# Adding the output bias by accumulating DMAs in device memory instead of by matmuls, and one more high half on ScalarE in every second quad

### What is the reference?

```python
x = x + attention(layernorm(x), ctx, ctx, wq, wk, wv, wo)      # this x is x1 below

W_in_sim  = quantize_w8(W_in, axis=0)
W_out_sim = quantize_w8(W_out, axis=1)
x_sim = quantize_a16(layernorm(x))         # round(x * 32767 / amax) * amax / 32767
hidden = gelu(x_sim @ W_in_sim + b_in)
hidden_sim = quantize_a16(hidden)          # one amax over all of hidden
x = x + (hidden_sim @ W_out_sim + b_out)
```

### What does the change do?

The scratch for x1 gets a row of 4 KB for each partition and quad. During attention GpSimd issues one accumulating DMA for each quad, once the stores of both of its pairs have landed; it adds b_out, broadcast over the 4 batch rows, to x1 in device memory. The steady steps of GpSimd's loop issue those of quads 0 to 26, the other five follow its last attention work. The bias matmuls and GpSimd's preparation of the bias rows go. In each second quad the high half of slice 4 moves from VectorE to ScalarE. The semaphore counts are adapted to that.

```diff
-HIGH_ON_ACT = (1, 3, 5, 6, 7)
+HIGH_ON_ACT = ((1, 3, 5, 6, 7), (1, 3, 4, 5, 6, 7))
+HIGHS = sum(len(v) for v in HIGH_ON_ACT)
...
-                sp.dma_start(x1_v[p], x1[p % 2].rearrange("p b d -> p (b d)")).then_inc(s_x1_st[p % 2], 16)
+                sp.dma_start(x1_dram[p // 2, :, p % 2 * 2 * D:(p % 2 + 1) * 2 * D], x1[p % 2].rearrange("p b d -> p (b d)")).then_inc(s_x1_st[p % 2], 16)
...
-                sp.dma_start(yq[m].rearrange("p (n k) -> p n k", n=2), rows(x1_q, q)).then_inc(s_x1_ld[m], 16)
+                sp.dma_start(yq[m], rows(x1_dram, q)).then_inc(s_x1_ld[m], 16)
...
             sp.wait_ge(S["b_max"], QUADS * FC // 2)
+            sp.wait_ge(s_bias, 16 * QUADS)
             load_x1(0, 0)
...
-                                                    stop=False, skip_group_check=True)
-                    if f == FC - 1:
-                        pe.wait_ge(S["bias_ready"], 1)
-                        for j in range(2):
-                            last = nc.tensor.matmul(bank[m * 2 + j][:, :].rearrange("p (b d) -> p b d", b=2), y_rows, bias_rows.unsqueeze(1).broadcast_to([P, 2, D]),
-                                                    start=False, stop=True, skip_group_check=True)
+                                                    stop=f == FC - 1 and s == 1, skip_group_check=True)
                     last.then_inc(S["c_f"], 1)
...
                 high(q, 3)
+                if 4 in HIGH_ON_ACT[m]:
+                    high(q, 4)
                 if more:
                     to_int(q + 1, 1 - m, 0)
...
+            def add_bias(q):
+                if q == 0:
+                    pool.wait_ge(S["b_out_in"], 16)
+                for m in range(2):
+                    pool.wait_ge(s_x1_st[m], 16 * (q + 1))
+                nc.gpsimd.dma_start(x1_dram[q].rearrange("l (n d) -> l n d", n=4), b_out_sb[:, :].unsqueeze(1).broadcast_to([P, 4, D]),
+                                    accum_op=ALU.add).then_inc(s_bias, 16)
...
                 if active(t, 3):
                     take_shift(t - 3)
+                q = (t - 9) // 2
+                if t % 2 == 0 and 0 <= q < QUADS - 5:
+                    add_bias(q)
...
             scale_both(PAIRS - 1)
-            pool.wait_ge(S["xm_ready"], 1)
...
-            nc.gpsimd.tensor_scalar(y_rows, y_rows, y_col[:, 0:1], None, ALU.mult).then_inc(S["bias_ready"], 1)
+            for q in range(QUADS - 5, QUADS):
+                add_bias(q)
...
-            V.reciprocal(y_inv, y_scale).then_inc(S["y_inverse"], 1)
...
-                    if f + 1 < FC and f + 1 not in HIGH_ON_ACT:
+                    if f + 1 < FC and f + 1 not in HIGH_ON_ACT[m]:
                         high(f + 1)
```

More of the change, by code:

```diff
@@ L40 @@
 C_TURN = C_HD + HD
-C_ROW = C_TURN + 1
-C_ALL = C_ROW + 6
+C_ALL = C_TURN + 1
 W_UP = 64.0
@@ L85, in constants @@
     table[:, C_TURN] = np.where(t % NF == 0, Q_DOWN, -Q_DOWN)
-    for k in range(9):
-        table[k, C_ROW + k % 3] = 1.0
-        table[k, C_ROW + 3 + k // 3] = 1.0
     return table.astype(np.float32), inv16
@@ L105, in xattn_ffn_kernel @@
     x_v = x.rearrange("(n b) l d -> n l b d", b=2)
-    x1_v = x1_dram
-    x1_q = x1_dram.rearrange("(q n) l k -> q l n k", n=2)
     out_q = out
@@ L130, in xattn_ffn_kernel @@
         kept = store_x[:, 1024:(QUADS + 1) * 1024].rearrange("p (q f t) -> p q f t", q=QUADS, f=FC - SAVED)
[L131 to L139, removed]
         b_in_sb = sb("b_in_sb", [P, FC], F32)
@@ L151, in xattn_ffn_kernel @@
         one = sb("one", [P, 12], F32)
-        y_inv = one[:, 10:11]
         x_amax, wo_top, x_up, h_amax, h_up, y_scale, wo_topr, wo_part, xm_part, hm_part = [
@@ L240, in xattn_ffn_kernel @@
             xi_done xhi_done xlo_done b_mm b_gelu b_max hmax_part hmax_all h_scale c_hq c_hi_act
-            c_hi_dve c_lo c_f c_out y_inverse bias_chain bias_ready kp_done kf_out k_done w2_done
+            c_hi_dve c_lo c_f c_out  kp_done kf_out k_done w2_done
             rsum_chain mt_zero half_ready center w_mean w_centred w_in_i w_in_staged w_out_scaled
@@ L247, in xattn_ffn_kernel @@
         s_t_in = sem("s_t_in")
+        s_bias = sem("s_bias")
         s_xt_in = sem("s_xt_in")
@@ L270, in active, with act_high, dve_high @@
             return 0 <= t - lagged < PAIRS
-        act_high = lambda q, f: q * len(HIGH_ON_ACT) + (HIGH_ON_ACT.index(f) + 1)
-        dve_high = lambda q, f: q * (FC - len(HIGH_ON_ACT)) + (f + 1 - sum(g < f for g in HIGH_ON_ACT))
+        def act_high(pairs, m, f):
+            return pairs * HIGHS + (m * len(HIGH_ON_ACT[0]) + HIGH_ON_ACT[m].index(f) + 1)
+        def dve_high(pairs, m, f):
+            return pairs * (2 * FC - HIGHS) + (m * (FC - len(HIGH_ON_ACT[0])) + f + 1 - sum(g < f for g in HIGH_ON_ACT[m]))
         block = ctx.enter_context(nc.Block())
@@ L624, in _, with output @@
             keep_warm(0, 10, inv16)
-            def output(q, m):
+            def output(q, m, pairs):
                 wait(pe, S["c_out"], (q - 1) * 2)
                 for f in range(FC):
-                    if f in HIGH_ON_ACT:
-                        wait(pe, S["c_hi_act"], act_high(q, f))
+                    if f in HIGH_ON_ACT[m]:
+                        wait(pe, S["c_hi_act"], act_high(pairs, m, f))
                     else:
-                        wait(pe, S["c_hi_dve"], dve_high(q, f))
+                        wait(pe, S["c_hi_dve"], dve_high(pairs, m, f))
                     for s in range(2):
@@ L638, in output @@
                                                     wout16[:, f, :], start=f == 0 and s == 0 and k % 2 == 0,
-                                                    stop=False, skip_group_check=True)
-                    if f == FC - 1:
-                        pe.wait_ge(S["bias_ready"], 1)
-                        for j in range(2):
-                            last = nc.tensor.matmul(bank[m * 2 + j][:, :].rearrange("p (b d) -> p b d", b=2), y_rows, bias_rows.unsqueeze(1).broadcast_to([P, 2, D]),
-                                                    start=False, stop=True, skip_group_check=True)
+                                                    stop=f == FC - 1 and s == 1, skip_group_check=True)
                     last.then_inc(S["c_f"], 1)
-            output(0, 0)
-            output(1, 1)
+            output(0, 0, 0)
+            output(1, 1, 0)
             with pe.Fori(1, QUADS // 2) as i:
-                output(i * 2, 0)
-                output(i * 2 + 1, 1)
+                output(i * 2, 0, i)
+                output(i * 2 + 1, 1, i)
         @block.scalar
@@ L1426, in _, with round_h @@
             then(V.tensor_scalar(y_scale, y_scale, 1.0 / INT16, None, ALU.mult))
-            V.reciprocal(y_inv, y_scale).then_inc(S["y_inverse"], 1)
-            def round_h(q, m, has_output=True):
+            def round_h(q, m, pairs, has_output=True):
                 def high(f):
@@ L1437, in rest @@
                 def rest(f):
-                    if f in HIGH_ON_ACT:
-                        dve.wait_ge(S["c_hi_act"], act_high(q, f))
+                    if f in HIGH_ON_ACT[m]:
+                        wait(dve, S["c_hi_act"], act_high(pairs, m, f))
                     else:
-                        dve.wait_ge(S["c_hi_dve"], dve_high(q, f))
+                        wait(dve, S["c_hi_dve"], dve_high(pairs, m, f))
                     V.scalar_tensor_tensor(gbuf[:, 1, f, :], hq[:, f, :], wout_rel[:, f:f + 1], gbuf[:, 0, f, :],
@@ L1458, in finish @@
                                        ALU.mult, ALU.add).then_inc(S["c_out"], 1)
-            round_h(0, 0, False)
-            round_h(1, 1)
+            round_h(0, 0, 0, False)
+            round_h(1, 1, 0)
             with dve.Fori(1, QUADS // 2) as i:
-                round_h(i * 2, 0)
-                round_h(i * 2 + 1, 1)
+                round_h(i * 2, 0, i)
+                round_h(i * 2 + 1, 1, i)
             for j in range(2):
@@ L1505 @@
     args.append(nc.dram_tensor("out_0", (shape[0] // 4, P, 4 * shape[2]), _mybir.dt.float32, kind="ExternalOutput").ap())
-    args.append(nc.dram_tensor("x1_scratch", (shape[0] // 2, P, 2 * shape[2]), _mybir.dt.float32, kind="Internal").ap())
+    args.append(nc.dram_tensor("x1_scratch", (shape[0] // 4, P, 4 * shape[2]), _mybir.dt.float32, kind="Internal").ap())
     args.append(nc.dram_tensor("hidden_scratch", (shape[0] // 4, P, SAVED * 4 * P), _mybir.dt.float32, kind="Internal").ap())
```

### What does the profiler show before the change?

How to read it: one execution, slowest core, us unless ns; L and a number is a source line. 1 busy time by engine, 2 the same in 40 slices (tenths; PEclk the granted TensorE clock), 3 DMA queues, 4 the chain that set the end, 5 groups by cost and what they waited for, 6 DMA issues and landing times.

```text
span 1081.1 us, 29028 instructions
## 1 busy us (share of the span) xinstructions
PE 1056.0 (98%) x9358; PEld 780.6 (72%) x9358; DVE 968.9 (90%) x2790; ACT 937.4 (87%) x1698; POOL 504.6 (47%) x674
## 2 busy tenths in 40 slices
PE   7899999999999999999998899999998999999998
PEld 5688888888888888888886344444444888888886
DVE  3788888888888889888898899999997999999998
ACT  4699999998888888888888688888888999999996
POOL 4688888888888888888887300000000000000000
PEclk9999999999999999999999999999999999999999
DMA  7333445334434333333331498999999899999995
GB/s 227 91 119 119 119 121 142 123 119 126 122 111 131 119 119 118 119 119 119 118 119 50 144 333 304 303 297 303 304 303 363 319 344 336 349 335 347 340 344 198
DMA packets 141425, 222.59 MB, mean 206 GB/s; under 512 B 72320, under 2 KB 92160, under 8 KB 137216
## 3 DMA queue, kind: packets, MB, share of 16 engines
q1 hardware_dynamic: 140224, 220.12, 61.7%
q10 hardware_dynamic: 1088, 1.05, 0.3%
HBM read 121.00 MB, written 83.89 MB: 190 GB/s over the span
## 4 chain that ended last, share of the span: by engine, by line
PE 73%; DVE 12%; issue 9%; ACT 2%; DMA 1%; DVEq 1%; POOL 1%; ACTq 0%; POOLq 0%
PE bank L606 20%; PE bank L437 8%; PE bank L450 7%; PE bank L512 7%; PE bank L488 7%; DVE arena L1442 7%; PE bank L462 6%; PE bank L500 5%; PE bank L474 5%; PE bank L527 5%; DVE arena L1435 2%; DVE arena L1457 1%; PE bank L637 1%; ACT arena L900 1%; DMA arena<-in_ctx_turned 1%
## 5 line engine op out<-in xcount | busy, mean ns | idle before, releaser
L637 PE MATMUL bank<-wout,arena 128*128 128x256 f16 x2048 | 235.5, 273 | 2.9 <-DVE arena L1435 0.9
L637 PEld LDWEIGHTS bank<-wout,arena 128*128 128x128 f16 x2048 | 195.6, 98 | 44.5 <-DVE arena L1442 13.2
L606 PE MATMUL bank<-arena,win 128*128 128x512 f16 x1024 | 221.3, 379 | 1.0 <-DVE arena L1393 0.9
L606 PEld LDWEIGHTS bank<-arena,win 128*128 128x128 f16 x1024 | 100.0, 98 | 122.4 <-issue 1.4
L1442 DVE SCALAR_TENSOR_TENSOR arena<-arena,wout_rel 128x512 f16<-128x512 int16 x256 | 183.1, 746 | 3.8 <-ACT arena L900 1.3
L857 ACT ACTIVATE arena<-bank,b_in_sb,z_scale 128x512 f32<-128x512 f32 x192 | 146.9, 777 | 15.1 <-PE bank L606 10.1
L723 ACT ACTIVATE arena<-arena 32x128 f32<-32x128 f32 x256 | 78.6, 307 | 50.7 <-DVE arena L1172 48.4
L657 ACT ACTIVATE arena<-bank 128x512 f32<-128x512 f32 (+1 forms) x196 | 115.2, 590 | 8.0 <-PE bank L437 4.6
L657 ACT ACTIVATE arena<-arena 128x512 f16<-128x512 f32 x192 | 112.9, 618 | 3.8 <-DMA arena<-in_ctx_turned 3.2
L893 ACT ACTIVATE arena<-arena,one 128x1536 int16<-128x1536 f32 x64 | 100.2, 1568 | 18.3 <-DVE arena L1442 15.4
L1407 DVE TENSOR_REDUCE hmax<-arena 128x1 f32<-128x1024 f32 x96 | 111.3, 1211 | 2.9 <-ACT arena L857 2.9
(11 more groups left out here) (125 smaller groups left out, 2074.4 us busy)
## 6 DMA issues: line engine op xcount, KB each, us to landing
hidden_scratch<-arena SPq DMA_DIRECT2D x32, 1536.0 KB, 5.6
arena<-hidden_scratch SPq DMA_DIRECT2D x64, 768.0 KB, 6.8
arena<-in_ctx_turned SPq DMA_DIRECT2D x64, 256.0 KB, 2.6
arena<-in_x_turned SPq DMA_DIRECT2D x64, 256.0 KB, 2.8
arena<-in_x SPq DMA_DIRECT2D x64, 256.0 KB, 3.8
x_scratch<-arena SPq DMA_DIRECT2D x64, 256.0 KB, 3.6
arena<-x_scratch SPq DMA_DIRECT2D x32, 512.0 KB, 5.9
out<-arena SPq DMA_DIRECT2D x32, 512.0 KB, 3.8
```

The source lines that it names most:

```text
L606: last = nc.tensor.matmul(bank[f][:, :].rearrange("p (n t) -> p n t", n=4), win16[:, f, c, :], xt[q % 3][:, s, :, c, :], start=s == 0 and ...
L637: last = nc.tensor.matmul(bank[m * 2 + k // 2][:, k % 2 * D:(k % 2 + 1) * D], gbuf[:, s, f, k * P:(k + 1) * P], wout16[:, f, :], start=f = ...
```

### What were the times without the change?

| what | value |
|---|---|
| median of 3 runs | 1082.83 us |
| the profiled execution, own time | 1082.9 us |
| its span in the trace | 1081.1 us |
| TensorE busy | 1056.0 us (98%) |
| VectorE busy | 968.9 us (90%) |
| ScalarE busy | 937.4 us (87%) |
| GpSimd busy | 504.6 us (47%) |

### What was predicted before the run?

VectorE was read as pacing the output stretch (222.0 of 225 us busy); in attention TensorE was busy 528.5 of 530. About -4 us in output and 0.5 us cost in attention gave 1079.4 us, range 1075.5 to 1091.

### Faster or slower?

New time over old: 1.0113, so slower.

The changed kernel takes 1094.95 us (median of 4 runs, 1093.88 to 1095.71); timed beside it, the kernel before takes 1082.78 us. The ratio is 1.0113 (95% interval 1.0094 to 1.0132): about 12 us slower. The profiled executions have spans of 1092.5 and 1081.1 us, 11.4 us apart.

What follows compares the result with a forecast made beforehand.

Steps and rivals of the forecast that it cites:

- The five DMAs at the end of attention: End of attention: the last five accumulating DMAs meet the first transposes; counted as nothing.
- The 27 DMAs in attention: Attention's steady steps: a little late work passed to TensorE and input loads perhaps later; cost put at 0.5 us.
- The term of the issue: Attention: GpSimd issues 27 accumulating DMAs, taken as 1 to 2 us each; no row prices an issue.
- it would fit in GpSimd's idle time: Attention: GpSimd idles 74.8 us, 2.8 us for each issue, so an issue of 1 to 2 us fits.
- The strongest way to a slower kernel: Attention: descriptors of 512 runs keep GpSimd 3.2 us per issue, 11 us longer, near 1090 us; slower by over 0.2%: 0.32.
- The output stage was to gain 4 us: Output: one high half leaves VectorE in each second quad, at most 5.6 us, about 3.5 kept; sum about -4 us.
- ScalarE's wait of 0.53 us per quad: Output: ScalarE's slack, 14.9 us over 28 quads, against 0.706 us for the high half; about 0.17 us too little.
- the bias matmuls were off the path: Output: the two bias matmuls, 16.7 us in 28 quads, 0.6 each, are off the path while VectorE paces.
- The 0.6 us expected at the very end: End of output: only the last quad's 0.6 us of bias matmuls stands before the end.

### Why was the prediction wrong?

It forecast 1079.4 us, 3.4 faster; measured were 1094.95, 12 slower. **The main cause: an accumulating DMA of 512 KB held the 16 DMA engines about 4.0 us, where a plain one of the same bytes from the same queue held them 1.3 us (time of the packets, in attention).** With the 32 DMAs made plain and nothing else changed, the kernel took 1081.15 us (ratio 0.9993 to before, 0.9984 to 1.0003); with them left out, 1081.56 us (ratio 1.0000). So the loss comes with the accumulation. That it acts mainly through the engines' time is read from the traces; issuing it also takes GpSimd 1.29 us instead of 0.76. Whether the longer time is that of the adding, or comes from the cut in 528 packets instead of 144, no run shows.

- **The five DMAs at the end of attention were counted as nothing. This step failed, by 7.4 us.** Without these five the ratio fell from 1.0113 to 1.0045 and the hidden layer went from 233.5 back to 227.3 us. In the kernel before, the DMA engines are busy 0.96 of this stage's time (608 to 830 us). The five DMAs added 17.6 us of work for all 16 engines, and two of them were issued only 7 and 17 us into the stage. SyncE issues the transposes of x that TensorE needs, and behind each a store of hidden values. The transposes landed after 7.8 us (median), where it was 3.8 before and 4.5 without the five; SyncE was held up in issuing them, the stores behind them came late, and ScalarE waited 39.8 us for those. The same five as plain DMAs, 5 x 1.3 = 6.5 us of work, left the hidden layer at 227.3 us. The prediction saw that the five meet the first transposes but gave no reason for counting them as nothing, and had no row on how much room the DMA engines had there. Why the queue stayed behind for the whole stage, about 220 us, is not shown. The Trainium skill, page "DMA: Bandwidth & Descriptors", section "SWDGE vs HWDGE vs iDMA", says that software and hardware queues feed the same 16 engines, which take turns between them. The transposes, which landed after 7.8 us with the five DMAs of GpSimd's queue and after 4.5 without them, agree with it.
- **The 27 DMAs in attention were put at 0.5 us; they cost 4.9 us (ratio 1.0045, 1.0032 to 1.0059, with those alone).** The term of the issue was sized right, 1 to 2 us forecast and 1.29 measured. That it would fit in GpSimd's idle time held only in part: 1.3 us of other GpSimd work in the same places cost 1.7 us (ratio 1.0016, 1.0005 to 1.0027), and TensorE's wait for GpSimd was 10.5 us with it, 3.5 with none and 1.9 before. I take it that some of the idle time stands ahead of work that TensorE needs soon. The other 3.2 us came with the accumulation. Two things differ in the traces: the wait of VectorE for x came to 41.7 us with the 27 DMAs alone (28.7 with none, 31.0 with plain ones, 32.6 with GpSimd busy and no DMA; but 49.3 in the changed kernel, whose DMAs are the same up to there, so one trace is good to some 8 us), and each 128x512 operation of GpSimd that writes float16 took 1.20 to 1.25 instead of 1.16 us, four of them in a step. No run separates these two, or shows that either is the cause.
- **The strongest way to a slower kernel was named as GpSimd's time for descriptors, 3.2 us per issue and 1090 us.** No row stood behind the 3.2 us; the issue took 1.29 us. The kernel was slower mainly through the DMA engines' time, which the prediction put at 0.5 us in attention and at nothing behind it. That this way's 1090 us came nearer to the measured time than the forecast is luck.
- **The output stage was to gain 4 us; it gained 0.2 to 0.5 of its 250.9 us.** The step that failed was the reading of ScalarE's wait of 0.53 us per quad as room that is short by only 0.17 us, so that 0.2 to 0.25 of each 0.35 us would stay. (Each slice of a quad is split in a high half and a rest; `to_int` is ScalarE's scaling of the next quad to int16.) That wait ends when VectorE finishes the rest of slice 2, and from there ScalarE needs `to_int` and one high half, 1.48 and 0.70 us, before VectorE can make the rest of slice 5. VectorE's own way to that point took about as long, 2.2 to 2.4 us. A high half taken from VectorE's side leaves ScalarE's as it is: VectorE waited 0.36 us there, and two quads took 15.35 us in both kernels. In the kernel without the DMAs, with the high half of slice 5 moved ahead of `to_int` in each second quad, two quads took 15.22 us and the kernel 1079.62 (ratio 0.9978, 0.9969 to 0.9988; 1.0000 without the move), so this path was the first limit. VectorE then waited 0.24 us for the next high half, and ScalarE stood still only 0.44 us of the 15.22.
- **That the bias matmuls were off the path fits the runs.** Without them and with all the rest of the output change, but no DMAs, the output stage took 250.6 us instead of 250.9. No run took them out alone. The 0.6 us expected at the very end cannot be told apart from the 0.2 to 0.5 that was seen.

### What carries over to other kernels?

Work moved to an idle DMA queue has to be priced in time of the 16 engines, and for an accumulating DMA not by its bytes: here it took three times a plain one. Before adding DMAs, look at the stage where they run or which they run into, however idle the issuing engine is: here one with a DMA share of 0.96 became 6.1 us longer by 17.6 us of added DMA work, and took 6.5 us of it without loss. A wait of an engine need not be slack: what it does after the wait may be what the other engine needs next. Follow the rows from the end of the wait to the next point where one of the two needs the other.

### What did the runs show that I had not expected?

- Accumulating costs DMA time but no more reads from device memory by the profile's count: 120.99 MB read with accumulating as with plain DMAs, 121.00 before. The Trainium skill's page "Collectives: The Full Stack", section "The bandwidth ceiling: the fold count and why AG ≠ RS ≠ AR", says that a reduce-scatter runs at half the rate of an all-gather because its add needs two source reads, with a measured ratio of 1.93. That ratio is of another kind of transfer. Here 4.0 us stand against 1.3, and against 1.5 us for plain DMAs of the same bytes in runs of 1 KB, issued by SyncE instead (0.082 x 460 / 26; its queue held the engines 48.3% of 460 us with 26 of them and 40.1% without): more than the 1.93, and the profile's count shows no second read.
- The accumulating DMA was cut in 528 packets, the plain one in 144 for the same shapes. Those plain DMAs of SyncE had about as many packets as the accumulating ones (524 each, worked out from the queue's counts with and without them) and cost no time, so the count of packets alone isn't the cost, at least in SyncE's queue.
- GpSimd stood 7.7 and 9.0 us before its fourth and fifth DMA in a row; with plain DMAs it still stood 5.0 us before the fifth. I read this as GpSimd being held by its queue when it issues back to back; no run tests it.
- Executions begin alike only to some us: the tenth step of GpSimd's loop began anywhere from 98.0 to 101.7 us in the eight traces, and executions of the kernel before took from 1080.3 to 1084.4 us in the experiments, so single spans compare no better than that.
